# One ring of three PSUM banks, the accumulator copied ahead of the exponentials, output weights prepared by GpSimd

## The edit

Maxima, projections, values and row sums of a pair take the banks 6, 7 and 5 in turn, in the order of TensorE's program; the items of the next batch element's first pair and of the start keep the banks they had. On ScalarE the copy of the accumulator stands ahead of the two exponentials of its double step, and each refill of a score bank right behind the exponential that emptied it. On VectorE the normalising of a pair's second half moves from double step 5 to 4. The rest of the attention output (`OTl`) goes from VectorE to GpSimd for all pairs but the last. The output weights are loaded in pair 1 and prepared by GpSimd in six pieces at the ninth step of pairs 1 to 6, in place of VectorE and ScalarE in the last pair. Some weight buffers trade places, and the copy of `W2h` now waits for the end of the output product.

```diff
+RING_FIRST, RING_NEXT, RING_MAIN = (3, 4, 0, 1), (0, 1), (0, 1, 2)
+def ring_uses():
+    uses, full, free = {}, [0] * 5, [0] * 5
+    def take(key, banks, signals=True):
+        bank = banks[len(taken) % len(banks)]
+        taken.append(bank)
+        uses.setdefault(key, []).append((bank, full[bank], free[bank]))
+        full[bank] += signals
+        free[bank] += 1
+    def take_item(b, p, item, banks):
+        for _ in range(2 if item[0] == "max" else 1):
+            take((b, p, item), banks)
+    for b in range(B):
+        taken = []
+        for item in PROLOGUE:
+            take_item(b, None, item, RING_NEXT if b else RING_FIRST)
+        for p in range(PAIRS):
+            taken = []
+            for d in range(STEP2):
+                for n in (2 * d, 2 * d + 1):
+                    if unit(p, n)[0] < PAIRS:
+                        take_item(b, p, unit(p, n)[1], RING_MAIN)
+                if product_beside(p, d):
+                    take_item(b, p, product_beside(p, d)[1], RING_MAIN)
+                if sums_beside(p, d):
+                    take((b, "sum", sums_beside(p, d)), RING_MAIN, False)
+        taken = []
+        take((b, "sum", (PAIRS - 1, 1)), (2,), False)
+        uses[b, "end"] = list(free)
+        if b == 0:
+            uses["first"] = [sum(1 for k, v in uses.items() if len(k) == 3 and k[1] is None for u in v if u[0] == n) for n in range(5)]
+    return uses
+RING = ring_uses()
...
-        Woh = at("Woh", [P, PAIRS, D], F32R, place[0])
-        Wof = at("Wof", [P, PAIRS, D], F32, place[0] + 8192)
-        Wol = at("Wol", [P, PAIRS, D], F32R, place[0] + 8192)
...
-        W1h = at("W1h", [P, KD, MLP], F32R, k1 + 16384)
-        Wqvkh = at("Wqvkh", [P, KD * 3 * D], F32R, k1 + 16384)
+        Woh = at("Woh", [P, PAIRS, D], F32R, k1 + 16384)
+        Wof = at("Wof", [P, PAIRS, D], F32, k1 + 24576)
+        Wol = at("Wol", [P, PAIRS, D], F32R, k1 + 24576)
+        W2h = at("W2h", [P, MB, D], F32R, k1 + 16384)
+        Wqvkh = at("Wqvkh", [P, KD * 3 * D], F32R, k1 + 24576)
...
+        W1h = at("W1h", [P, KD, MLP], F32R, place[0])
...
-        W2h = at("W2h", [P, MB, D], F32R, place[0])
+        xTh = at("xTh", [P, KD, T], F32R, place[0])
...
-        small_ps = ps[:, 5, :]
-        ring = [ps[:, n, :] for n in (6, 7, 0, 1)]
+        ring = [ps[:, n, :] for n in (6, 7, 5, 0, 1)]
...
-                    else:
+                    if p == 1:
+                        sp.wait_ge(mod_done, MOD_OPS)
                         sp.wait_ge(st_full, (b * PAIRS + p) * STEPS + 1 + ST_CREDIT)
                         sp.dma_start(Wof[:, :, :], W_out.rearrange(rows, p=P)).then_inc(wo_ld, 16)
                     if last and b < B - 1:
...
+            def output_weights(b, n):
+                kind, half = divmod(n, 2)
+                js = slice(half * PAIRS // 2, (half + 1) * PAIRS // 2)
+                if kind == 0:
+                    pool.wait_ge(wo_ld, 16 * (b + 1))
+                    g_.tensor_tensor(Wof[:, js, :], Wof[:, js, :], gates[:, b, 0:1, :].to_broadcast([P, PAIRS // 2, D]),
+                                     ALU.mult).then_inc(wof_done, 1)
+                elif kind == 1:
+                    pool.wait_ge(wof_done, 2 * b + 2)
+                    g_.tensor_copy(Woh[:, js, :], Wof[:, js, :]).then_inc(woh_done, 1)
+                else:
+                    pool.wait_ge(woh_done, 2 * b + 2)
+                    g_.tensor_tensor(Wol[:, js, :], Wof[:, js, :], Woh[:, js, :].bitcast(F32),
+                                     ALU.subtract).then_inc(wol_done, 1)
+            def attention_rest(b, p):
+                pool.wait_ge(oh_done, b * (PAIRS + 1) + p + 1)
+                g_.tensor_tensor(OTl[:, p, :], OT[:, p, :], OTh[:, p, :].bitcast(F32), ALU.subtract).then_inc(ol_done, 1)
...
+                        if s == 0 and p > 1:
+                            attention_rest(b, p - 2)
+                        if s == 10 and last:
+                            attention_rest(b, p - 1)
+                        if s == WO_STEP and 0 < p < 7:
+                            output_weights(b, p - 1)
...
                         if d == 0 and p > 0:
                             normalise(b, p - 1, 0)
-                        if d == 5 and p > 0 and not last:
-                            normalise(b, p - 1, 1)
...
                         if d == 4 and p > 0 and not last:
                             over_sums(b, p - 1, 1, 1)
+                            normalise(b, p - 1, 1)
...
-                        if p > 0 and d == (5 if last else REST_STEP):
-                            attention_rest(b, p - 1, slice(0, T))
...
-                            if d == GATE_STEP:
-                                dve.wait_ge(wo_ld, 16 * (b + 1))
-                                v.tensor_tensor(Wof[:, :, :], Wof[:, :, :], gates[:, b, 0:1, :].to_broadcast([P, PAIRS, D]),
-                                                ALU.mult).then_inc(wof_done, 1)
-                            if d == WOL_STEP:
-                                dve.wait_ge(woh_done, b + 1)
-                                v.tensor_tensor(Wol[:, :, :], Wof[:, :, :], Woh[:, :, :].bitcast(F32),
-                                                ALU.subtract).then_inc(wol_done, 1)
...
-                        for s in (2 * d, 2 * d + 1):
-                            exponential(b, p, s)
                         if d == 1 and p > 0:
                             take_output(b, p - 1, 1)
                         if d == 5:
                             take_output(b, p, 0)
                         S = g * STEPS + 2 * d + 2
+                        exponential(b, p, 2 * d)
+                        if d not in (3, 7):
+                            fill(S)
+                        exponential(b, p, 2 * d + 1)
                         if d == 3:
                             take_negative_maxima(b, p, 1)
-                            fill(S + 1)
-                        elif d < 7:
-                            fill(S)
-                            fill(S + 1)
-                        elif not last:
+                        if d == 7 and not last:
                             take_negative_maxima(b, p + 1, 0)
+                        if d < 7 or not last:
                             fill(S + 1)
...
-                            if d == WO_SPLIT:
-                                act.wait_ge(wof_done, b + 1)
-                                a.copy(Woh[:, :, :], Wof[:, :, :]).then_inc(woh_done, 1)
...
                 act.wait_ge(w2f_done, b + 1)
+                act.wait_ge(y_full, b * 24 + 8)
                 a.copy(W2h[:, :, :], W2s[:, :, :]).then_inc(w2h_done, 1)
...
-                pe.wait_ge(wol_done, b + 1)
+                pe.wait_ge(wol_done, 2 * b + 2)
+                pe.wait_ge(ol_done, (b + 1) * (PAIRS - 1))
```

More of the change, by code:

```diff
@@ L49 @@
 STEP2 = STEPS // 2
[L51 to L55, removed]
 BIAS_STEP = 4
-GATE_STEP = 2
-WO_SPLIT = 3
-WOL_STEP = 4
+WO_STEP = 8
 STAT_STEPS = (1, 3)
 LEAD_STEP = 6
-REST_STEP = 7
 VECTOR_ADDS = 9
@@ L141, in ln_seq @@
     return b * 4 + k + (1 if b < B - 1 else 0)
[L144 to L158, removed]
 def for_pairs(emit):
@@ L319, in dit_kernel @@
         wv_ld, wvh_done, wv_done = sem("wv_ld"), sem("wvh_done"), sem("wv_done")
-        ring_full = [sem("ring_full0"), sem("ring_full1"), sem("ring_full2"), sem("ring_full3")]
-        ring_free = [sem("ring_free0"), sem("ring_free1"), sem("ring_free2"), sem("ring_free3")]
-        bank5_full, bank5_free = sem("bank5_full"), sem("bank5_free")
+        ring_full = [sem("ring_full0"), sem("ring_full1"), sem("ring_full2"), sem("ring_full3"),
+                     sem("ring_full4")]
+        ring_free = [sem("ring_free0"), sem("ring_free1"), sem("ring_free2"), sem("ring_free3"),
+                     sem("ring_free4")]
         neg_full, sum_full, rec_done = sem("neg_full"), sem("sum_full"), sem("rec_done")
@@ L343, in dit_kernel @@
             sem("qt_full"), sem("qt_done"), sem("ctx_full"), sem("ctx_done"), sem("ya_full"), sem("ya_done"))
[L345 to L351, removed]
         x_v = x.rearrange("b (p t) d -> b p t d", p=P)
@@ L648, in over_sums @@
                 g2 = (b * PAIRS + p) * 2 + c
-                before = b * BANK5_B + BANK5["sum", (p, c)]
+                bank, _, before = RING[b, "sum", (p, c)][0]
                 dve.wait_ge(norm_done, g2 + 1)
@@ L652, in over_sums @@
                     dve.wait_ge(sum_full, g2 + 1 + SUM_CREDIT)
-                    v.reciprocal(rec[:, :], small_ps).then_inc(bank5_free, 1)
-                    dve.wait_ge(bank5_free, before + 2)
+                    v.reciprocal(rec[:, :], ring[bank]).then_inc(ring_free[bank], 1)
+                    dve.wait_ge(ring_free[bank], before + 2)
                     dve.sem_inc(rec_done, 1)
                 else:
-                    dve.wait_ge(bank5_free, before + 2)
+                    dve.wait_ge(ring_free[bank], before + 2)
                     cs = slice(part * CH // 2, (part + 1) * CH // 2)
```

(100 more changed lines are left out.)

21 lines of the change are left out of this document (6 added, 15 removed).

## The program it belongs to

```python
x = x + g_msa * attention(modulate(layernorm(x)), W_qkv, W_out, b_out)   # softmax over 1024 keys
x = x + g_mlp * (gelu(modulate(layernorm(x)) @ W1 + b1) @ W2 + b2)
...
q, k, v = heads of layer_norm(x) @ Wq, Wk, Wv      # softmax of q over d, of k over n
y = q @ (k^T v)
x = x + gate_msa * (silu(layer_norm(y) * (1 + scale) + shift) @ out_W + out_b)
```

## The kernel as it stood

| What | Before |
|---|---|
| time, median of 3 runs | 1198.69 us (1195.8 to 1199.96) |
| profiled execution: time, span | 1197.77 us, 1195.9 us |
| TensorE busy | 1115.1 us (93%) |
| VectorE busy | 783.6 us (66%) |
| ScalarE busy | 714.0 us (60%) |
| GpSimd busy | 588.2 us (49%) |
| from 240 to 300 us: TensorE, VectorE, ScalarE, GpSimd busy | 58.02, 37.25, 39.76, 41.61 us |
| GpSimd's additions of 128 x 1024 (line 539) | 180, mean 2469 ns |
| granted TensorE clock, mean | 0.991 of full speed |

### Profiler output for the unedited kernel

How to read it: one execution, slowest core, us unless ns; L and a number is a source line. 1 busy time by engine, 2 the same in 40 slices (tenths; PEclk the granted TensorE clock), 3 DMA queues, 4 the chain that set the end, 5 groups by cost and what they waited for, 6 DMA issues and landing times. The chain is left out here.

```text
span 1195.9 us, 17664 instructions
## 1 busy us (share of the span) xinstructions
PE 1115.1 (93%) x6816; PEld 713.3 (60%) x6816; DVE 783.6 (66%) x1166; ACT 714.0 (60%) x864; POOL 588.2 (49%) x305
## 2 busy tenths in 40 slices
PE   6999999999999998999989999999999999889997
PEld 5655555555555553788776555555555555439985
DVE  4656665666666678865874556665656666787685
ACT  3166666666666677483245666666666666674543
POOL 2076667667666768000003666765666665621000
PEclk9999999999999999999999999999999999999998
DMA  6000000000000011201002000000000000110100
GB/s 155 18 1 10 10 10 10 1 10 9 10 1 10 9 29 52 79 1 44 1 1 80 9 2 9 10 10 1 19 3 8 10 1 1 36 71 10 36 1 36
DMA packets 27362, 24.61 MB, mean 21 GB/s; under 512 B 6416, under 2 KB 24720, under 8 KB 27280
## 3 DMA queue, kind: packets, MB, share of 16 engines
q1 hardware_dynamic: 27280, 23.49, 6.4%
HBM read 21.38 MB, written 2.10 MB: 20 GB/s over the span
## 5 line engine op out<-in xcount | busy, mean ns | idle before, releaser
L539 POOL TENSOR_TENSOR acc<-acc,pb 128x1024 f32<-128x1024 f32 x180 | 444.4, 2469 | 174.1 <-ACT pb L1119 159.8
L696 DVE TENSOR_REDUCE mpart<-ps 128x1 f32<-128x512 f32 x512 | 329.3, 685 | 249.1 <-PE ps L1297 246.2
L1119 ACT ACTIVATE pb<-ps 128x1024 f32<-128x1024 f32 x256 | 248.5, 1023 | 224.3 <-PE ps L1327 222.6
L1297 PE MATMUL ps<-pt 64*128 64x512 f32 x1536 | 247.5, 425 | 28.9 <-DVE mpart L696 19.9
L1347 PE MATMUL ps<-pb,vn 128*64 128x512 f32 x1024 | 247.5, 604 | 16.9 <-ACT o_raw L1092 16.9
L1297 PEld LDWEIGHTS ps<-pt 64*128 64x128 f32 x1536 | 132.1, 185 | 181.4 <-issue 156.8
L1078 ACT COPY ps<-mb 128x1024 f32<-128x1024 f32 x222 | 220.1, 1033 | 1.0
L1327 PE MATMUL ps<-pt 64*128 64x512 f32 x1536 | 199.6, 391 | 3.8 <-ACT ps L1078 3.6
L1327 PEld LDWEIGHTS ps<-pt 64*128 64x128 f32 x1536 | 143.6, 184 | 45.6 <-ACT ps L1078 10.6
L1347 PEld LDWEIGHTS ps<-pb,vn 128*64 128x64 f32 x1024 | 63.7, 136 | 130.1 <-issue 96.3
L539 POOL TENSOR_TENSOR acc<-pb 128x1024 f32<-128x1024 f32 x30 | 72.1, 2403 | 134.4 <-ACT pb L1119 134.4
(11 more groups left out here) (158 smaller groups left out, 1599.5 us busy)
## 6 DMA issues: line engine op xcount, KB each, us to landing
wraw<-in_L_cond_W_qkv_dram SPq DMA_DIRECT2D x32, 128.0 KB, 2.2
xs<-in_x_dram SPq DMA_DIRECT2D x4, 512.0 KB, 4.6
wvraw<-in_L_cond_W_qkv_dram SPq DMA_DIRECT2D x16, 128.0 KB, 2.2
Wof<-in_L_cond_W_out_dram SPq DMA_DIRECT2D x2, 1024.0 KB, 5.3
W1s<-in_L_cond_W_dram SPq DMA_DIRECT2D x2, 1024.0 KB, 4.9
W2s<-in_L_cond_W_dram SPq DMA_DIRECT2D x2, 1024.0 KB, 7.2
out_dram<-xs SPq DMA_DIRECT2D x4, 512.0 KB, 2.6
Wm<-in_L_cond_W_mod_dram SPq DMA_DIRECT2D x2, 512.0 KB, 5.9
```

The lines of the kernel that those rows point to most:

```text
L539: g_.tensor_tensor(acc[:, c, :, :], other, pb[:, s % 4, :, :], ALU.add).then_inc(presum_done, 1)
L696: v.tensor_reduce(mpart[:, h * TPC + t, kc:kc + 1], ring[bank], AX.X, ALU.max).then_inc(ring_free[bank], 1)
L1119: a.activation(pb[:, s % 4, :, :], st[s % 2], ACT.Exp, scale=DH ** -0.5).then_inc(exp_done, 1)
L1297: i = mm(ring[banks[h]], q[par][hs, qs], k[par][hs, ks], start=(q is qh and k is kh), stop=q is ql)
```

## A guess before measuring

The prediction took TensorE to set the pace in the pairs, with only its waits winnable: 1198.7 - 15 (accumulator waits) - 2 (refill waits) + 0.5 (later copy of `W2h`) = 1182 us, range 1176 to 1192 us.

## Timing with the edit

The kernel now needs 3.5% less time.

The changed kernel takes 1158.04 us (1155.55 to 1160.73, 4 runs) against 1199.33 us before in the same comparison, a ratio of 0.9649 with a 95% interval of 0.9621 to 0.9677.

The account below looks back on a forecast made before the run.

Parts of the forecast that it names:

- Groups back to back, so only recorded waits can be won: Steady pairs: TensorE, busy 58.02 us of 60 from 240 to 300 us, sets the pace; only its waits can be won.
- Work taken from VectorE is worth nothing by itself: In the steady pairs, relieving VectorE (or ScalarE) was claimed to gain nothing by itself, since TensorE sets the pace.
- The 19.9 us of waits for maxima stay almost as they are: TensorE's 19.9 us of waits for maxima, mostly outside the steady pairs, were left almost unchanged.
- 15 of the 16.9 us of waits for the accumulator are won: TensorE's value products wait 16.9 us for the accumulator's copy; earlier normalising and copy were to win 15 us.
- 2 of the 3.6 us of waits for refills are given back: Refilling score banks at once and freeing the last pair of weight work: some 2 of 3.6 us won.
- The later copy of `W2h`: Might cost about 1 us per batch element, put at 0 to 2 us in all; 0.5 us in the sum.
- GpSimd's pieces stand at free steps and cost nothing: About two pieces per pair, 2.5 us each, at steps without an addition; GpSimd had 18 us of 60 to spare.
- The forecast of how it might end slower: Shared ring ties maxima to projections: 0.3 us more in some 110 places, 33 us added, giving 1215 us; slower: chance 0.05.

## Afterwards

### Why the prediction was wrong

The kernel did get faster, but by 41 us where 17 were forecast, and the gain came from another part of the change. That the direction came out right was luck in the main: the ring of three banks, which gave the gain, was counted at nothing, and was named only as the way in which the kernel might end slower.

**The main cause.** The gain is the third bank of the ring. With the ring as the only change the kernel took 1156.6 us against 1201.5, and with the ring alone taken out of the changed kernel it took 1200.7 us. In each double step TensorE makes raw scores for a first set of maxima, the scores of two steps, and raw scores for a second set of maxima. On two banks the second maxima need both banks of the first, which VectorE reduces in 1.29 us, beginning 1 us after TensorE's group does; the scores between take 1.37 us by themselves. So the second maxima came 0.26 us late (1.63 us after the scores' start), with their weights not loaded ahead, which stretched that group from 0.77 to 0.89 us: 0.38 us in each of six of the eight double steps. Double step 0 lost 0.75 us, because there VectorE also made the rest of the attention output ahead of its reductions; part of that stood in the list, as waits of 0.47 us. Double step 5 gained nothing, since TensorE then waited for the accumulator's copy instead. That is 3.04 us per pair, 42.6 us in 14 pairs. With three banks they need only the first head's bank, free one reduction earlier, and one left from the step before. That it is the wait for the reductions was shown with the banks left as they were: with maxima over half the columns (0.76 us for two reductions) each double step became as short as with three banks, and the kernel took 1151.7 us.

**"Groups back to back, so only recorded waits can be won": the step that failed.** TensorE's busy time (58.02 us of 60) was read as need, and the ring was put at nothing. A matmul's recorded end is modelled, and the scores' ends ran over most of the wait behind them: 42.6 us could be won that no list of waits of TensorE showed, but for some 5 us in double step 0. Three signs stood in the trace: the second maxima began 0.15 us after a reduction ended in 114 of 116 double steps (259.59 against 259.44 in one of them); the weight load ahead of them began 0.50 us after the last one ended, although weights are loaded ahead elsewhere; and over the span the weight loads of the maxima stood idle 237 times for 156.8 us, of which after the change 121 times and 96.7 us remain.

**"Work taken from VectorE is worth nothing by itself."** This followed from the same step and failed with it. With the reductions over half the columns, and nothing of TensorE's work changed, the kernel took 1151.7 us against 1201.5: how long VectorE takes, and in which order, decides when a bank comes free.

**"The 19.9 us of waits for maxima stay almost as they are."** The recorded sum did stay, at 19.5 us, and said nothing: with the ring as the only change it was 10.6 us, and with ScalarE's new order and the earlier normalising added, which makes VectorE free the banks later in double step 5, it was 19.4 us.

**"15 of the 16.9 us of waits for the accumulator are won."** The waits went, as forecast, but not the time. With ScalarE's order and the place of the normalising as the only change the kernel gained 3.9 us. The earlier normalising that lets the copy start stands on VectorE ahead of the first maxima's reductions, and frees the banks for the second maxima later: a wait of 0.86 us for the accumulator became one of 0.89 us for maxima. On three banks the trade is better, and without the weight work the order gave 8.2 us. In the changed kernel itself it gave about 2: with the order alone put back there, the waits for the accumulator were 22.2 us again, other waits were 16 us less, and the kernel took 1160.0 us against 1158.0.

**"2 of the 3.6 us of waits for refills are given back."** They grew to 9.2 us. Of these, 6.1 us stand in pair 1, behind the weight work's wait for its load; with ring and order changed and without the weight work the sum was 5.1 us. The later copy of `W2h`, which the sum takes at 0.5 us, was not measured by itself.

**"GpSimd's pieces stand at free steps and cost nothing."** In the steady pairs that held: one takes 52.48 us with them and 52.46 without. But the first of the six pieces of output weights waits 13.45 us for its load, and the wait goes through the additions, the exponentials and the refills to TensorE, 4 us per batch element. Without the weight work, with ring and order changed, the kernel took 1148.4 us, 9.6 us less than the changed one; pair 1 explains 8 of these, and where the rest goes was not isolated. With ScalarE's old order and the old place of the normalising the same weight work cost only 3.4 us (1156.6 to 1160.0, not clear of the noise); why its price depends on the order was not isolated either.

**The forecast of how it might end slower**, maxima tied to projections through the shared ring, did not come about: in the steady pairs of the changed kernel only double step 5 shows a wait for a bank (0.69 us), and there VectorE has the normalising ahead of its reductions; with the ring as the only change no steady pair shows one.

### What to carry to other kernels

Where TensorE looks fully busy, compare the starts of its groups with the end of whatever frees their output banks, and look for gaps in its weight loads: a start that follows such an end by 0.15 us each time, as in 114 of 116 double steps here, is most likely a wait, whatever the list says. A gap alone does not show it: the first maxima's weight loads, behind the value products, have one of 0.81 us in both kernels. A ring has enough banks when the one taken next is freed well before TensorE reaches it with no wait at all, so the time between must be measured without the wait (1.37 us here, not 1.63). What one part of a change is worth depends on the others: the order gave 3.9 us on the kernel before, 8.2 us on the ring, and some 2 us on ring and weight work. Before an engine is given a piece of work at an idle step, look at when its input lands, since a wait there holds up everything behind it in the same queue.

### What was not expected of the hardware

The normalising of 128 x 512, which reads two tensors from SBUF, takes 0.68 us in the kernel before (median of 32) and 1.81 to 1.85 us in most places of the changed one. There the second halves, which the change moved, meet GpSimd's addition, and the first halves meet the rests of the attention output that GpSimd now makes:

```profile
218.89 2.40 POOL L520 TENSOR_TENSOR OTl<-OT,OTh 128x1024 fp32r<-128x1024 f32 x1
...
220.00 1.84 DVE L695 TENSOR_TENSOR OT<-o_raw,rec 128x512 f32<-128x512 f32 x1
...
248.44 2.37 POOL L566 TENSOR_TENSOR acc<-pb 128x1024 f32<-128x1024 f32 x1 [3.49 <-ACT pb L1122]
...
249.54 1.81 DVE L695 TENSOR_TENSOR OT<-o_raw,rec 128x512 f32<-128x512 f32 x1
...
253.03 4.90 POOL L566 TENSOR_TENSOR acc<-acc,pb 128x1024 f32<-128x1024 f32 x2 [2.23 <-ACT pb L1122]
...
253.91 1.29 DVE L721 TENSOR_REDUCE mpart<-ps 128x1 f32<-128x512 f32 x2 [0.52 <-PE ps L1295]
```

The second one ends at 251.35, 0.54 us after the addition's end at 250.81, and the first at 221.84, 0.55 us after the rest's end at 221.29. In the kernel before with only the order of ScalarE and the place of the normalising changed, it lasted 1.46 us and ended at 258.21, again 0.54 us after the addition's end (255.30 + 2.37 = 257.67), so it seems to stand until GpSimd is done. The reductions, which read PSUM, keep their 1.29 us beside an addition. The Trainium skill (SBUF — State Buffer, section SBUF: two separate sides) says that a VectorE operation with two SBUF inputs and a GpSimd operation that reads SBUF share a port that one holds for its whole instruction while the other stands; the three ends agree with that. It makes the earlier normalising dearer: moved by a double step, it fell beside an addition.
